# Graph attention with residual and layer norm: mean of all entities as a tiny term in PSUM, guard steps interleaved with the next unit's first passes

**Profile.** The page is one execution under the profiler, slowest core; times in us unless marked ns, Lnnn a source line. Parts: engine busy times, 40 slices in busy tenths (PEclk is TensorE's granted clock), DMA queues, the critical chain, the costliest instruction groups (busy, mean ns, idle before and its releaser), DMA issues.

```text
span 1147.9 us, 49251 instructions
## 1 busy us (share of the span) xinstructions
PE 988.1 (86%) x22888; PEld 492.9 (43%) x22888; DVE 1026.9 (89%) x1503; ACT 1025.3 (89%) x989; POOL 128.8 (11%) x151
## 2 busy tenths in 40 slices
PE   3328989899999989989998999899898989989993
PEld 2113444444444445546444445444454444445441
DVE  7979988999999998999998999999989999999224
ACT  3469999999999999999989999999999999899992
POOL 3001101110111012101110112111011111110000
PEclk8659999999999999999999999999999999999997
DMA  9996788668786788678678778877697677873000
GB/s 217 223 188 103 130 147 141 113 121 148 136 166 116 142 140 162 112 144 142 116 154 149 127 125 158 151 120 133 122 184 129 117 130 140 158 123 65 3 21 10
DMA packets 77917, 150.01 MB, mean 131 GB/s; under 512 B 10960, under 2 KB 11024, under 8 KB 77584
## 3 DMA queue, kind: packets, MB, share of 16 engines
q0 software_dynamic: 65536, 134.23, 67.6%
q1 hardware_dynamic: 12176, 12.63, 3.6%
HBM read 278.94 MB, written 2.13 MB: 245 GB/s over the span
## 4 chain that ended last, share of the span: by engine, by line
PE 38%; DVE 23%; issue 16%; DMA 11%; ACT 10%; POOL 1%; SPq 0%; POOLq 0%; ACTq 0%; DVEq 0%
PE h_ps L802 18%; DVE junk L484 11%; DMA marks<-in_adj_dram 10%; PE den_ps L814 10%; PE act_ps L787 8%; ACT probs L385 7%; DVE dve_ps L562 4%; DVE marks L475 3%; PE dve_ps L787 2%; ACT act_ps L375 2%; DMA ent_sb<-n_L_gnn_entity_embs_dram 1%; PE dve_ps L834 0%; POOL marks L280 0%; DVE y_a L611 0%; DVE y_a L606 0%
## 5 line engine op out<-in xcount | busy, mean ns | idle before, releaser
L484 DVE CUSTOM_DVE_ANT_0 junk<-v_bcast,marks 128x2048 bf16<-128x2048 bf16 (+1 forms) x376 | 585.6, 1606 | 2.1
L802 PE MATMUL h_ps<-probs,ent_sb 128*32 128x512 f32 x4096 | 530.4, 594 | 4.2 <-issue 4.1
L385 ACT ACTIVATE probs<-act_ps,v2k_col 128x1024 f32<-128x1024 f32 x416 | 458.1, 1101 | 48.0 <-PE act_ps L787 47.4
L375 ACT ACTIVATE act_ps<-w_bcast,v_col 128x1024 f32<-128x1024 f32 x416 | 465.0, 1118 | 10.5
L787 PEld LDWEIGHTS act_ps<-shift_diag,marks 128*32 128x32 bf16 x13312 | 241.3, 97 | 318.4 <-issue 165.6
L787 PE MATMUL act_ps<-shift_diag,marks 128*32 128x128 bf16 x13312 | 286.3, 221 | 99.0 <-ACT act_ps L375 47.7
L814 PE MATMUL den_ps<-probs,ones_f 128*32 128x512 f32 x2048 | 281.9, 592 | 1.7 <-issue 1.4
L289 POOL DMA_DIRECT2D marks<-in_adj_dram x120 | 102.8, 861 | 894.8 <-PE act_ps L787 847.9
L802 PEld LDWEIGHTS h_ps<-probs,ent_sb 128*32 128x32 f32 x4096 | 130.8, 110 | 139.1 <-issue 117.0
L475 DVE TENSOR_SCALAR marks<-marks 128x2048 bf16<-128x2048 bf16 x240 | 157.3, 707 | 32.1 <-DMA marks<-in_adj_dram 32.0
L562 DVE TENSOR_SCALAR dve_ps<-w_bcast,nv_col,vk_col 128x1024 f32<-128x1024 f32 x96 | 129.0, 1344 | 24.7 <-ACT probs L388 23.0
(11 more groups left out here) (99 smaller groups left out, 265.6 us busy)
## 6 DMA issues: line engine op xcount, KB each, us to landing
marks<-in_adj_dram POOLq DMA_DIRECT2D x128, 1024.0 KB, 13.5
w_bcast<-w_kept_rows SPq DMA_DIRECT2D x8, 512.0 KB, 11.2
ent_sb<-n_L_gnn_entity_embs_dram SPq DMA_DIRECT2D x4, 512.0 KB, 6.9
probs<-in_x_dram SPq DMA_DIRECT2D x1, 2048.0 KB, 11.0
x_now<-in_x_dram SPq DMA_DIRECT2D x8, 256.0 KB, 9.2
out_dram<-y_b SPq DMA_DIRECT2D x8, 256.0 KB, 7.5
marks<-in_L_gnn_a_dram SPq DMA_DIRECT2D x2, 0.2 KB, 2.3
w_kept_rows<-w_rows SPq DMA_DIRECT2D x1, 32.0 KB, 6.0
```

The costliest lines, as they stand in the source:

```text
L375: nc.scalar.activation(act_ps[n % 2][:, :], w8_bcast[:, s % 2, :], ACT.Relu, bias=v8_col[:, j:j + 1]).then_inc(act_written, 1)
L385: nc.scalar.activation(probs[:, t % RING, :], act_ps[nth_of_act(u, t) % 2][:, :], ACT.Exp, bias=v2k_col[:, j:j + 1]).then_inc(exp_done, 1)
L484: nc.vector.tensor_tensor_reduce(out=junk[:, n % 2, 0:width], in0=v_bcast[:, first:first + width], in1=marks[slot(g)][:, b, at:at + width] ...
L802: mm = nc.tensor.matmul(h_ps[h * F + k * G:h * F + (k + 1) * G, :], ent_sb[:, j, k * G:(k + 1) * G], probs[:, t % RING, h * HB:(h + 1) * H ...
```

**Timings so far.**

- time, median of 3 runs: 1140.6 us (1137.87 to 1143.76)
- profiled execution: its own time, its span: 1149.66 us, 1147.9 us
- TensorE busy: 988.1 us (86%)
- VectorE busy: 1026.9 us (89%)
- ScalarE busy: 1025.3 us (89%)
- granted TensorE clock, mean of the span: 0.969

**Task.**

```python
Wh, We = x @ W, ent @ W                       # x: 8192 x 64 items, ent: 8192 x 64 entities
scores = (Wh @ a1)[:, None] + (We @ a2)[None, :]
e = where(scores > 0, scores, 0.2 * scores)
e = where(adj > 0, e, -9e15)                  # adj: 8192 x 8192 int32
h = softmax(e, axis=1) @ ent + x              # a row without any mark gets the mean of all entities
return layernorm(x + elu(h), axis=-1)
```

**Patch.** Three parts. A row without marks used to be found by a flag, and the mean of all entities was added to it with two VectorE passes per stage; now the denominators in PSUM are preset to 2^-90 instead of 0, the mean times 2^-90 is put under the sums by one more matmul per unit, and flag and passes are gone. `shift_diag` is built in eight instructions, one for each block, instead of one. The guard's steps stay in order, but between them stand four cleans and the first three half-row maxima of the unit after next (`g`), which `period` then leaves out.

```diff
+    TINY = 2.0 ** -90
-        NEPI, EPI_W, EPI_Y, EPI_LOW, EPI_X, EPI_VAR = 23, 7, 8, 14, 16, 22
+        BEGUN = 3
+        NEPI, EPI_W, EPI_Y, EPI_LOW, EPI_X, EPI_VAR = 19, 5, 6, 10, 12, 18
-            def guard(u):
+            def guard(u, g=None):
+                def meanwhile(k):
+                    if g is not None and k < HN:
+                        clean(g, 0, k)
+                    elif g is not None:
+                        maxes_of_half(g, 0, range(k - HN, k - HN + 1))
-                chained(nc.vector.tensor_reduce(g_a[:, :], vmax_part[:, u % 2, :, :], AX.X, ALU.max), guard_step, n + 1)
+                nc.vector.tensor_reduce(g_a[:, :], vmax_part[:, u % 2, :, :], AX.X, ALU.max).then_inc(guard_step, 1)
+                meanwhile(0)
+                dve.wait_ge(guard_step, n + 1)
...
                 nc.vector.tensor_copy(e_keep[:, u % (2 * H), :, 0], e_round[:, :, 0]).then_inc(guard_step, 1)
-                nc.vector.tensor_tensor(shift_diag[:, u % 2, :, :],
-                                        ident_b[:, :].rearrange("p (o n) -> p o n", o=1).broadcast_to([P, NB, P]),
-                                        e_round[:, :, :].broadcast_to([P, NB, P]), ALU.mult).then_inc(shift_ready, 1)
+                meanwhile(6)
+                dve.wait_ge(guard_step, n + 7)
+                for b in range(NB):
+                    ins = nc.vector.tensor_scalar(shift_diag[:, u % 2, b, :], ident_b[:, :], e_keep[:, u % (2 * H), b, :],
+                                                  None, ALU.mult)
+                ins.then_inc(shift_ready, 1)
...
-                nc.vector.memset(dve_ps[:, HB:HB + NB], 0.0).then_inc(cleared, 1)
+                nc.vector.memset(dve_ps[:, HB:HB + NB], TINY).then_inc(cleared, 1)
...
-                chained(nc.vector.tensor_scalar(e_flag[:, :, :], e_a[:, :, :], 0.0, None, ALU.is_equal), epi_step, n + 4)
-                chained(nc.vector.tensor_tensor(e_b[:, :, :], e_a[:, :, :], e_flag[:, :, :], ALU.add), epi_step, n + 5)
...
-                chained(nc.vector.tensor_tensor(y_b[:, :, :], mean_ent[:, :, :].broadcast_to([P, NB, F]),
-                                                rows_of(e_flag[:, :, :]), ALU.mult), epi_step, n + 11)
-                chained(nc.vector.tensor_tensor(y_a[:, :, :], y_a[:, :, :], y_b[:, :, :], ALU.add), epi_step, n + 12)
...
-                if more:
+                if more and u:
+                    maxes_of_half(a, 0, range(BEGUN, HN))
+                elif more:
                     clean_half(a, 0, range(HN))
                     maxes_of_half(a, 0, range(HN))
...
-                    guard(v)
+                    guard(v, (v + 1) * UC if v + 1 < NU else None)
...
+                    nc.vector.tensor_scalar(mean_ent[:, 0, :], mean_ent[:, 0, :], TINY, None, ALU.mult).then_inc(pro_dve, 1)
...
+                    nc.tensor.matmul(dve_ps[:, 0:HB], ones_f[0:1, :], mean_ent[0:1, :, :].broadcast_to([1, NB, F]),
+                                     start=True, stop=True, skip_group_check=True)
                 nc.tensor.matmul(dve_ps[:, b * P:(b + 1) * P], hsum[:, b * P:(b + 1) * P], ident_f[:, :],
-                                 start=(b == 0), stop=True, skip_group_check=True)
+                                 start=False, stop=True, skip_group_check=True)
```

More of the change, by code:

```diff
@@ L146, in gat_resnorm_kernel @@
         e_b = sb("e_b", [P, NB, 1], fp32)
-        e_flag = sb("e_flag", [P, NB, 1], fp32)
         e_rstd = sb("e_rstd", [P, NB, 1], fp32)
@@ L509, in maxes_of_rows @@
                     maximum(g, b, 0, QC, passes_before(g) + HN + b)
-            def guard(u):
+            def guard(u, g=None):
                 s = u // H
                 n, w_now = u * NGUARD, w_col[:, s * NB:(s + 1) * NB]
-                dve.wait_ge(maxed, PIECES if u == 0 else passes_before((u + 1) * UC))
-                chained(nc.vector.tensor_reduce(g_a[:, :], vmax_part[:, u % 2, :, :], AX.X, ALU.max), guard_step, n + 1)
[L517 to L526, removed]
-                nc.vector.tensor_copy(e_keep[:, u % (2 * H), :, 0], e_round[:, :, 0]).then_inc(guard_step, 1)
-                nc.vector.tensor_tensor(shift_diag[:, u % 2, :, :],
-                                        ident_b[:, :].rearrange("p (o n) -> p o n", o=1).broadcast_to([P, NB, P]),
-                                        e_round[:, :, :].broadcast_to([P, NB, P]), ALU.mult).then_inc(shift_ready, 1)
@@ new lines, in guard @@
+                nc.vector.tensor_scalar(g_b[:, :], g_a[:, :], 1.0 / UNIT, NEAR / UNIT, ALU.mult, ALU.add)\
+                    .then_inc(guard_step, 1)
+                meanwhile(1)
+                dve.wait_ge(guard_step, n + 2)
+                nc.vector.scalar_tensor_tensor(out=g_a[:, :], in0=g_b[:, :], scalar=v_min[:, 0:1],
+                                               in1=w_now, op0=ALU.max, op1=ALU.add).then_inc(guard_step, 1)
+                meanwhile(2)
+                dve.wait_ge(guard_step, n + 3)
@@ new lines, in guard @@
+                nc.vector.scalar_tensor_tensor(out=g_b[:, :], in0=g_a[:, :], scalar=ALPHA, in1=g_a[:, :],
+                                               op0=ALU.mult, op1=ALU.max).then_inc(guard_step, 1)
+                meanwhile(3)
+                dve.wait_ge(guard_step, n + 4)
+                nc.vector.scalar_tensor_tensor(out=g_a[:, :], in0=w_now, scalar=ALPHA, in1=g_b[:, :],
+                                               op0=ALU.mult, op1=ALU.subtract).then_inc(guard_step, 1)
+                meanwhile(4)
@@ new lines, in guard @@
+                dve.wait_ge(guard_step, n + 5)
+                nc.vector.tensor_scalar(e_round[:, :, 0], g_a[:, :], k_col[:, 0:1], LIFT, ALU.subtract, ALU.mult)\
+                    .then_inc(guard_step, 1)
+                meanwhile(5)
+                dve.wait_ge(guard_step, n + 6)
+                nc.vector.tensor_copy(e_keep[:, u % (2 * H), :, 0], e_round[:, :, 0]).then_inc(guard_step, 1)
+                meanwhile(6)
[3 more added lines that the diff above has]
+                                                  None, ALU.mult)
@@ L589, in join @@
                 chained(nc.vector.tensor_tensor(e_a[:, :, 0], wd[:, 0, :], wd[:, 1, :], ALU.add), epi_step, n + 3)
-                chained(nc.vector.tensor_scalar(e_flag[:, :, :], e_a[:, :, :], 0.0, None, ALU.is_equal), epi_step, n + 4)
-                chained(nc.vector.tensor_tensor(e_b[:, :, :], e_a[:, :, :], e_flag[:, :, :], ALU.add), epi_step, n + 5)
-                chained(nc.vector.reciprocal(e_a[:, :, :], e_b[:, :, :]), epi_step, n + 6)
+                chained(nc.vector.reciprocal(e_b[:, :, :], e_a[:, :, :]), epi_step, n + 4)
                 chained(nc.vector.tensor_tensor(wr[:, :, :, 0], weight[:, :, :],
-                                                e_a[:, :, :].rearrange("p b o -> p o b").broadcast_to([P, H, NB]), ALU.mult),
-                        epi_step, n + 7)
+                                                e_b[:, :, :].rearrange("p b o -> p o b").broadcast_to([P, H, NB]), ALU.mult),
+                        epi_step, n + 5)
                 nc.vector.tensor_tensor(halves(y_a[:, :, :]), turned_h, halves(rows_of(wr[:, 1, :, :])), ALU.mult)\
@@ L604, in add_first @@
                 chained(nc.vector.tensor_tensor(h_first[:, :, :], h_first[:, :, :], rows_of(wr[:, 0, :, :]), ALU.mult),
-                        epi_step, n + 9)
-                chained(nc.vector.tensor_tensor(y_a[:, :, :], y_a[:, :, :], h_first[:, :, :], ALU.add), epi_step, n + 10)
-                chained(nc.vector.tensor_tensor(y_b[:, :, :], mean_ent[:, :, :].broadcast_to([P, NB, F]),
-                                                rows_of(e_flag[:, :, :]), ALU.mult), epi_step, n + 11)
-                chained(nc.vector.tensor_tensor(y_a[:, :, :], y_a[:, :, :], y_b[:, :, :], ALU.add), epi_step, n + 12)
+                        epi_step, n + 7)
+                chained(nc.vector.tensor_tensor(y_a[:, :, :], y_a[:, :, :], h_first[:, :, :], ALU.add), epi_step, n + 8)
                 dve.wait_ge(x_loaded, 16 * (s + 1))
-                chained(nc.vector.tensor_tensor(y_a[:, :, :], y_a[:, :, :], x_now[:, :, :], ALU.add), epi_step, n + 13)
+                chained(nc.vector.tensor_tensor(y_a[:, :, :], y_a[:, :, :], x_now[:, :, :], ALU.add), epi_step, n + 9)
                 nc.vector.tensor_scalar(y_b[:, :, :], y_a[:, :, :], 0.0, None, ALU.min).then_inc(epi_step, 1)
@@ L618, in elu_and_mean @@
                 chained(nc.vector.scalar_tensor_tensor(out=y_c[:, :, :], in0=y_a[:, :, :], scalar=0.0, in1=y_c[:, :, :],
-                                                       op0=ALU.max, op1=ALU.add), epi_step, n + 15)
+                                                       op0=ALU.max, op1=ALU.add), epi_step, n + 11)
                 chained(nc.vector.scalar_tensor_tensor(out=y_a[:, :, :], in0=y_c[:, :, :], scalar=-1.0, in1=x_now[:, :, :],
-                                                       op0=ALU.add, op1=ALU.add), epi_step, n + 16)
```

(13 more changed lines are left out.)

**After the run.** The kernel now needs 6.7% more time.

The changed kernel takes 1218.4 us (median of four runs, 1213.05 to 1219.99) against 1140.4 us on the same chip: a ratio of 1.067, 95% interval 1.063 to 1.070, 78 us slower. The profiled execution took 1219.85 us, its span is 1218.1 us.

A forecast was written before the change was run, and what follows sets the result against it. The prediction took a loop through `shift_diag`, TensorE's tiles, a load and VectorE to bound the kernel, not VectorE's amount of work. It summed 1140.6 + 73 + 4 - 2 = 1215 us, range 1185 to 1240 us.

The forecast's parts named there:

- The passes delay `shift_diag`, and each of 14 units pays: In each of the 14 interleaving units, cleans and maxima ahead of `shift_diag` make it late: net 5.2 us each, +73 us.
- About 6.3 us are put ahead of it: On VectorE, four cleans (2.76 us) and three half-row maxima (1.21 us each) come ahead of `shift_diag`: about 6.3 us.
- TensorE has about a microsecond of slack, and its stall for the rest, 5.2 us a unit, is the loss: At the old unit's end, TensorE has about a microsecond of slack and must stall beyond it; net 5.2 us per unit.
- The loop is closed by the load that tile 16 frees; the work moved only makes VectorE wait longer for that load: From `shift_diag` through tile 16's load to the next `shift_diag`, 67.9 us; moved work only brings VectorE earlier to that load.
- The extra matmul adds perhaps 4 us, the eight blocks come out even, the two passes save 2 us at the end: Per-unit matmul inside loop +4 us; eight block instructions even with one of 1.22 us; last stage's removed passes -2 us.
- The other side: TensorE's backlog covers the late `shift_diag`, VectorE's work limits: 1.8 us per stage comes off, about 1121 us; faster: chance 0.07.

**Why the prediction was right in the time, and where its mechanism failed.**

The main cause: the seven passes put between the guard's steps make `shift_diag` 5.3 us later on VectorE (8.0 instead of 2.66 us from the guard's first step, 5.7 us at the mean with the waits for loads in it). TensorE's program has tile 0 of the new unit, which needs `shift_diag`, ahead of the old unit's last 40 products, so those sums become late with it. VectorE, which the moved work used to keep busy until they came, now waits 5.4 us in every unit for them. With the guard's chain in one piece and the rest of the change left in, the kernel took 1155.9 us where before took 1153.6, a ratio of 1.002: the place of the seven passes is the whole loss of 78 us. That the loop runs through these sums is read from the traces; no run changed TensorE's order.

- **"The passes delay `shift_diag`, and each of 14 units pays": right.** With only the four cleans between the steps the guard was 2.0 us longer (2.5 at the mean with its waits for loads) and a unit cost 2.1 us more than with the unbroken chain (29.3 us over 14 units). The whole change costs 78 / 14 = 5.6 us per unit by the times, and 5.2 us by the two traces (65.8 to 71.0 us).
- **"About 6.3 us are put ahead of it": somewhat too much.** It was 5.3 us, 5.7 with the waits for loads. A small step of the guard that took 0.2 us of VectorE's time in the chain mostly runs under the pass next to it.
- **"TensorE has about a microsecond of slack, and its stall for the rest, 5.2 us a unit, is the loss": the slack is there, the sum built on it is not.** TensorE stood for `shift_diag` 4.0 us per unit, 1.7 us less than the guard grew. But a unit did not grow by that stall. It grew by the 5.7 us of the guard on VectorE itself, less the 0.5 us by which the copy of the old sums now follows `shift_diag` sooner (7.9 against 8.4 us). 6.3 - 1.1 was forecast, 5.7 - 0.5 came; that both make 5.2 is luck.
- **"The loop is closed by the load that tile 16 frees; the work moved only makes VectorE wait longer for that load": this step failed.** VectorE's waits for loads are 33.0 us, before 32.0. It waits instead for the last sums of the old unit, 92.7 us where it was 18.1. TensorE has the last products of the old unit queued behind tile 0 of the new one, though they do not need `shift_diag`. Before, VectorE had 8.4 us of work between `shift_diag` and its copy of those sums, a write, four cleans and four half-row maxima, and the sums ended 7.4 us behind `shift_diag`; the change moved seven of those eight cleans and maxima away and left 2.6 us, while the sums end 7.9 us behind it. So of 6.2 us of work moved away only 0.5 us are saved. With no loads at all in the loop the changed kernel took 1177.8 us and the kernel before, in the same form, 1115.3: 62.6 us of the loss are there without any load. That the rest, some 15 us, is the load's share is the difference of two experiments, not a direct measurement. The load's loop had been read from one unit, with 3.8 us of waiting for a load; no wait for a load was longer in the middle of that run, where 14 of them make 19.7 us between 270 and 1000 us.
- **TensorE's lower clock behind the stall was in no term.** In 13 of the 14 units TensorE restarts at a lower granted clock, and the mean over the 8 to 10 us around the restart is 0.68 to 0.81. In the one unit that kept 1.00 the sums ended 6.0 us behind `shift_diag` instead of 7.2 to 9.0, and VectorE waited 3.6 us instead of 4.8 to 6.4. So a part of the wait for the sums is the clock: by an estimate from two such units (7.5 and 5.8 us from the start of tile 0 to the end of the sums) 1.7 us in each of 13 units, some 22 us. No run took it out by itself.
- **"The extra matmul adds perhaps 4 us, the eight blocks come out even, the two passes save 2 us at the end": small terms, not told apart.** No row carried the 4 us. Together the three are between -1.4 and +5.5 us by the run with the unbroken chain, though the extra matmul takes 17.9 us of TensorE's time in all. The guard is 0.3 us longer with the eight blocks. At the end 0.8 us were saved, not 2: from the copy of the last sums to the issue of the last store it was 16.9 us and is 16.1, since the extra matmul, 1.1 us, lies there too.
- **The other side, "TensorE's backlog carries it over and the kernel gets faster":** it did not; TensorE waited for `shift_diag` in each of the 14 units, 56 us in all (91.5 less 35.1 at the start).

Not tried: letting TensorE do the last products of the old unit ahead of tile 0 of the new one, which might take the late sums out of the loop.

The Trainium skill (Perfetto Trace Analysis, Optimization Strategy) has one find the gaps on the engine of interest and the semaphore that ends each. The changed kernel's trace agrees: of VectorE's gaps those that end with the sums come to 92.7 us, those that end with a load to 33.0. In the kernel before they were 18.1 and 32.0 us, so these sums showed as the limit only after the change.

**What to carry to other kernels.**

Work that follows a hand-over to another engine is not idle filling: it may be what covers the receiver's latency. Before moving it ahead of the hand-over to hide small steps, add up what it delays (here 5.3 us of delay for a gain of about 1 us in the steps) and look at the next wait behind the place it leaves. When a loop seems closed by a load, take the load out in both versions and compare the two; the difference that stays is not the load's.

**What the runs showed of the hardware that was not expected.**

TensorE restarts at a lower clock after most of these stalls. The windows of TensorE in the changed kernel around the next unit's start (stretch, length, busy time, granted clock, DMA share, GB/s); it had stood for 4.3 us until 499.80:

```profile
494.00:498.00 4.00, 1.47 (x16) 1.00 0.51 55
...
500.00:502.00 2.00, 2.00 (x44) 0.63 1.12 211
502.00:504.00 2.00, 2.00 (x35) 0.52 1.15 219
504.00:506.00 2.00, 2.00 (x68) 1.00 1.10 206
```

A group of eight sum products, 1.04 us in the timeline at a granted clock of 1.00, took 1.96 us right behind the stall. These are products that VectorE waits for: from the start of tile 0 at 499.80 to the end of the sums it is 7.5 us. In one unit of the 14, behind a stall of 2.97 us, the granted clock stayed at 1.00, and the same work took 5.8 us (928.62 to 934.43):

```profile
928.62 0.63 PE L810 MATMUL act_ps<-shift_diag,marks 128*32 128x128 bf16 x32 [2.97 <-DVE shift_diag L553]
...
933.39 1.04 PE L837 MATMUL den_ps<-probs,ones_f 128*32 128x512 f32 x8
```

So a stall can cost 1.7 us more than its own length. Before, the granted clock was 1.00 all through the same part of a unit (466 to 472 us). TensorE's busy time shows it too: 1027.7 us with the stalls and 1008.8 us with the guard's chain in one piece, for the same 22920 instructions. The Trainium skill (TensorE: Matmul & The Clock Gate, Part 1) says that the clock has two levels, 1.2 GHz for an idle array and 2.4 GHz for a busy one; the 0.52 of full speed agrees with the lower.

On VectorE a step that does not wait for the one ahead starts before that one's record ends: in the changed kernel the first clean starts at 417.98, 0.10 us into the guard's reduce of 0.19 us. The Trainium skill (VectorE: DVE Perf Modes, The DRAIN you can't avoid) says that a next operation that is not held starts earlier; the trace agrees. This is what the interleaving did gain: the chain alone (2.97 us with the eight blocks) and the seven passes (6.2 us) would be 9.2 us one behind the other, and take 8.0.
